# A bitonic key sort whose cross-partition stages are turned on TensorE, in a four-layer graph network kernel

**Profile.** How to read it: one execution, slowest core, us unless ns; L and a number is a source line. 1 busy time by engine, 2 the same in 40 slices (tenths; PEclk the granted TensorE clock), 3 DMA queues, 4 the chain that set the end, 5 groups by cost and what they waited for, 6 DMA issues and landing times.

```text
span 3050.3 us, 43434 instructions
## 1 busy us (share of the span) xinstructions
PE 1921.7 (63%) x15828; PEld 1417.0 (46%) x15828; DVE 2389.9 (78%) x4179; ACT 688.4 (23%) x1353; POOL 1235.4 (41%) x1034
## 2 busy tenths in 40 slices
PE   6500799999988944333333333333367499989992
PEld 5400455554545623333233223222345498889882
DVE  7999755232799866888888888988733899999994
ACT  3100344210016501111111111111112244434440
POOL 0000300330003006777777777777764000006993
PEclk9755799999799955555555555555568699999996
DMA  1000211233221004555555555555531000000001
GB/s 46 0 0 0 83 77 81 77 95 136 90 114 41 11 14 116 153 152 152 152 152 154 145 148 153 144 151 142 153 91 27 1 2 2 2 2 24 2 2 43
DMA packets 156711, 238.69 MB, mean 78 GB/s; under 512 B 68034, under 2 KB 85076, under 8 KB 154125
## 3 DMA queue, kind: packets, MB, share of 16 engines
q10 hardware_dynamic: 58176, 105.93, 10.9%
q0 software_dynamic: 32576, 59.60, 8.6%
q1 hardware_dynamic: 65805, 71.03, 7.0%
HBM read 152.80 MB, written 83.65 MB: 78 GB/s over the span
## 4 chain that ended last, share of the span: by engine, by line
PE 33%; POOL 28%; DVE 20%; issue 12%; DMA 5%; ACT 1%; POOLq 0%; SPq 0%; ACTq 0%; DVEq 0%
POOL shared L607 21%; POOL T L635 7%; PE bank L775 7%; PE bank L1037 5%; PE bank L1030 4%; PE bank L899 4%; DVE sort_memory L1447 3%; PE bank L778 3%; DVE sort_memory L1448 3%; PE bank L751 2%; DMA shared<-table,idx 2%; DMA idx<-m_dram 2%; PE bank L691 1%; PE bank L693 1%; DVE sort_memory L1434 1%
## 5 line engine op out<-in xcount | busy, mean ns | idle before, releaser
L607 POOL DMA_INDIRECT shared<-table,idx x808 | 814.1, 1008 | 406.5 <-issue 237.7
L858 PE MATMUL bank<-ident,shared 128*128 128x128 f32 x808 | 225.3, 434 | 665.6 <-DMA shared<-table,idx 665.6
L635 POOL DMA_INDIRECT T<-row_scan,last_row x50 | 259.4, 5188 | 726.0 <-DMA row_scan<-T 711.4
L858 PEld LDWEIGHTS bank<-ident,shared 128*128 128x128 f32 x808 | 144.4, 217 | 746.2 <-DMA shared<-table,idx 741.4
L1642 DVE TENSOR_TENSOR_SCAN shared<-shared,bank 128x512 f32<-128x512 f32 x202 | 258.5, 1280 | 171.4 <-PE bank L858 133.5
L1037 PE MATMUL bank<-shared,R 128*128 128x216 f32 (+1 forms) x1500 | 344.5, 360 | 0.0
L1211 ACT ACTIVATE shared<-bank 128x512 f32<-128x512 f32 x202 | 120.6, 597 | 943.2 <-PE bank L866 935.4
L1862 DVE TENSOR_TENSOR R<-R,doubled_memory 99x1368 bf16<-99x1368 bf16 x350 | 298.6, 853 | 0.0
L1030 PE MATMUL bank<-R 99*128 99x75 bf16 x6300 | 279.9, 200 | 24.8 <-issue 14.4
L1030 PEld LDWEIGHTS bank<-R 99*128 99x128 bf16 x6300 | 256.4, 99 | 73.6 <-issue 47.5
L1307 ACT ACTIVATE shared<-bank 128x450 f32<-128x450 f32 x350 | 195.8, 562 | 297.9 <-PE bank L1030 296.5
(11 more groups left out here) (351 smaller groups left out, 2969.5 us busy)
## 6 DMA issues: line engine op xcount, KB each, us to landing
shared<-restart_max ACTq DMA_DIRECT2D x202, 256.0 KB, 3.7
scan<-shared ACTq DMA_DIRECT2D x202, 256.0 KB, 3.4
shared<-count_dram SPq DMA_DIRECT2D x10, 2812.5 KB, 9.9
count_dram<-shared SPq DMA_DIRECT2D x7, 2812.5 KB, 8.6
shared<-table,idx POOLq DMA_INDIRECT x808, 3.5
idx<-m_dram SPq DMA_DIRECT2D x202, 2.0 KB
T<-keep_rows SPq DMA_DIRECT2D x2, 1575.0 KB
row_scan<-T SPq DMA_DIRECT2D x12, 256.0 KB, 3.1
```

Source lines behind the costliest of these rows:

```text
L607: pool.indirect_dma_start(rows[:, s, j, :], None, table_dram, bass.IndirectOffsetOnAxis(ap=idx[s][:, j:j + 1], axis=0))\
L635: pool.indirect_dma_start(whole_rows[:, t, :], None, row_scan, bass.IndirectOffsetOnAxis(ap=last_row[:, t:t + 1], axis=0))\
L858: mm = pe.transpose(bank[s][:, j:512:4], rows[:, s, j, :], ident[:, :])
```

**Starting point.**

| | before |
|---|---|
| median of 3 runs | 3,060.06 us (3,055.92 to 3,062.81) |
| the profiled execution, its time | 3,052.2 us |
| its span | 3,050.3 us |
| TensorE busy | 1,921.7 us, 63% |
| VectorE busy | 2,389.9 us, 78% |
| ScalarE busy | 688.4 us, 23% |
| GpSimd busy | 1,235.4 us, 41% |
| granted TensorE clock, mean | 0.734 |

**Computes.**

```python
edge_index = jnp.stack([src, dst])
x = _layernorm(x + _L0_gnn_ref(x, edge_index, ...), axis=-1)   # nodes, nbr = both directions
                                                               # order = lexsort((nbr, nodes)); complex layer, twice
x = _layernorm(x + _L1_gnn_ref(x, edge_index, ...), axis=-1)   # normalised segment_sum
x = _layernorm(x + _L2_gnn_ref(x, edge_index, ...), axis=-1)   # segment_max of differences, then a dense block
x = _layernorm(x + _L3_gnn_ref(x, edge_index, edge_weight, ...), axis=-1)   # weighted segment_sum
```

**Modification.** Only the first sort changes. The keys are seen as 7 blocks of 128 by 128 (896 columns of the 1,024; 103,125 edges fit in them). Stages of stride under 128 run along the rows. From the eighth round on, each round first has its blocks transposed on TensorE into PSUM, so that the stages across partitions run along rows too, and is then transposed back: 20 turns in all, each in two halves of 4 and 3 blocks. The last turn back lays the keys out as before, in 1,024 columns. The stages next to a turn are cut in the same halves. A stage that reads PSUM first copies the upper keys to SBUF. Whole-block signs replace the sign products of each stage.

TensorE's queue gets, for each turn, the transposes, then two of the 39 pair parts, then a number of 128 by 512 bf16 products whose result nobody reads (209 in all: 13 after most turns into the row form, 0 to 22 after the others).

```diff
--- before.py
+++ after.py
@@ -78,6 +78,10 @@
 EPS = 1e-5
 STAGES = [(k, s) for k in range(1, SORT_BITS + 1) for s in range(k - 1, -1, -1)]
 LAST = len(STAGES) % 2
+KB = 7
+TURNS = 2 * (SORT_BITS - KB)
+BLOCKS = -(-E // (P * P))
+HALF_A, WIDTH = 4 * P, BLOCKS * P
 WORK = [3 if s >= 10 else 2 for _, s in STAGES]
 SORTED_FIRST = 20
 DONE = sum(WORK[:SORTED_FIRST])
...
@@ -345,6 +350,7 @@
         a_ready, a_taken = sem("a_ready"), sem("a_taken")
         v_ready, v_taken = sem("v_ready"), sem("v_taken")
         dve_step = sem("dve_step")
+        keys_sorted, keys_turned = sem("keys_sorted"), sem("keys_turned")
         firsts_ready, firsts_stored = sem("firsts_ready"), sem("firsts_stored")
         looking, landed = sem("looking"), sem("landed")
         ends_found, ends_stored, ends_before = sem("ends_found"), sem("ends_stored"), sem("ends_before")
@@ -710,7 +716,18 @@
             pe.wait_ge(coef_ready, 1)
             pe.wait_ge(a_taken, AJ["h1i", G - 1] + 1)
             pe.wait_ge(neg_ready, 1)
-            for j, part in pair_parts:
+            def turn_keys(n):
+
+                source = keys[sum(1 for k, s in STAGES if k < KB + 1 + n // 2 or (k == KB + 1 + n // 2 and n % 2 and s >= KB)) % 2]
+                for half in range(2):
+                    pe.wait_ge(keys_sorted, 2 * n + (2 if n == TURNS - 1 else half + 1))
+                    b = bank[4 + 2 * (n % 2) + half]
+                    for i in range(4 if half == 0 or n == TURNS - 1 else BLOCKS - 4):
+                        block = source[:, 4 * half + i:SF:8] if n == TURNS - 1 else source[:, (4 * half + i) * P:(4 * half + i + 1) * P]
+                        mm = pe.transpose(b[:, i * P:(i + 1) * P], block, ident[:, :])
+                    mm.then_inc(keys_turned, 1)
+
+            def pair_part(j, part):
                 b = a_bank(("pair", j, part))
                 if part:
                     pe.wait_ge(a_taken, AJ["pair", j, part - 1] + 1)
@@ -722,6 +739,21 @@
                     for above in range(part):
                         mm = pe.matmul(o, neg_ident[:, :], split_pair[above][:, t, :], start=False, stop=above == part - 1)
                 mm.then_inc(a_ready, 1)
+
+            def stay_busy(n, count):
+
+                b = bank[4 + 2 * ((n + 1) % 2)]
+                for _ in range(count):
+                    pe.matmul(b[:, :], iota_bf[:, :], split_pair[0][:, 0:2, :].rearrange("p t f -> p (t f)"), start=True, stop=True)
+
+            for n in range(TURNS):
+                turn_keys(n)
+                own = pair_parts[2 * n:2 * n + 2]
+                for j, part in own:
+                    pair_part(j, part)
+                if n < TURNS - 1:
+                    stay_busy(n, 3 * (KB if n % 2 else n // 2 + 1) - 4 * len(own))
+            assert len(pair_parts) <= 2 * TURNS
 
 
             pe.wait_ge(firsts_ready, 2)
@@ -1366,6 +1398,9 @@
             step(dve.tensor_copy(bit_sign[:, 0:7], pint[:, 1:8]))
             step(dve.tensor_scalar(bit_sign[:, 0:7], bit_sign[:, 0:7], -2.0, 1.0, ALU.mult, ALU.add))
             step(dve.tensor_tensor(pair_sign[:, 1:7], bit_sign[:, 1:7], bit_sign[:, 0:6], ALU.mult))
+            step(dve.tensor_scalar(pair_sign[:, 0:1], bit_sign[:, 0:1], -1.0, None, ALU.mult))
+            step(dve.tensor_scalar(pair_sign[:, 7:8], bit_sign[:, 6:7], -1.0, None, ALU.mult))
+            step(dve.memset(keys[1][:, WIDTH:SF], PAD_KEY))
 
 
             dve.wait_ge(funcs_ready, 3)
@@ -1463,8 +1498,125 @@
 
                     flip_partitions(new, bit_sign[:, k - 9:k - 8])
 
-            for j in range(len(STAGES)):
-                exchange(j, False)
+            turns = [0]
+
+            def paired(view, stride):
+                v = view.rearrange("p (b two s) -> p b two s", two=2, s=stride)
+                return v[:, :, 0, :], v[:, :, 1, :]
+
+            def least_and_most(source, target, in_psum=False, half=0):
+                (lo, hi), (new_lo, new_hi) = source, target
+                if in_psum:
+
+                    kept = other_key[:, 512 * (half or 0):512 * (half or 0) + 512]
+                    if len(hi.shape) == 3:
+                        held = kept[:, 0:hi.shape[1] * hi.shape[2]].rearrange("p (b s) -> p b s", s=hi.shape[2])
+                    else:
+                        held = kept[:, 0:hi.shape[1]]
+                    step(dve.tensor_copy(held, hi))
+                    hi = held
+                dve.tensor_tensor(new_lo, lo, hi, ALU.min).then_inc(dve_step, 1)
+                dve.tensor_tensor(new_hi, lo, hi, ALU.max).then_inc(dve_step, 1)
+                steps[0] += 2
+
+            def keep(source, target):
+                dve.tensor_copy(target, source).then_inc(dve_step, 1)
+                steps[0] += 1
+
+            def exchange_blocks(s, left, right, out, half=None, in_psum=False):
+
+                def of(j):
+                    return (left if j < 4 else right)[:, (j % 4) * P:(j % 4 + 1) * P]
+
+                def to(j, n=1):
+                    return out[:, j * P:(j + n) * P]
+
+                if s == 2 * KB + 2:
+                    least_and_most((left[:, 0:3 * P], right[:, 0:3 * P]), (to(0, 3), to(4, 3)), in_psum, half)
+                    keep(of(3), to(3))
+                elif s == 2 * KB + 1:
+                    if half != 1:
+                        least_and_most(paired(left, 2 * P), paired(to(0, 4), 2 * P), in_psum, half)
+                    if half != 0:
+                        least_and_most((of(4), of(6)), (to(4), to(6)), in_psum, half)
+                        keep(of(5), to(5))
+                else:
+                    if half != 1:
+                        least_and_most(paired(left, P), paired(to(0, 4), P), in_psum, half)
+                    if half != 0:
+                        least_and_most((of(4), of(5)), (to(4), to(5)), in_psum, half)
+                        keep(of(6), to(6))
+
+            def flip(view, by=-1.0):
+                step(dve.tensor_scalar(view, view, by, None, ALU.mult))
+
+            def signs_in_blocks(keys_now, k):
+
+                if k == 1:
+                    flip(keys_now[:, 0:WIDTH].rearrange("p (b two s) -> p b two s", two=2, s=2)[:, :, 0, :])
+                elif k < KB:
+                    flip(keys_now[:, 0:WIDTH].rearrange("p (b four s) -> p b four s", four=4, s=2 ** (k - 1))[:, :, 1:3, :])
+                else:
+                    lo, hi = paired(keys_now[:, 0:WIDTH], P // 2)
+                    flip(lo, bit_sign[:, 0:1])
+                    flip(hi, pair_sign[:, 0:1])
+
+            def signs_of_half(keys_now, k, half):
+
+                cols = slice(0, HALF_A) if half == 0 else slice(HALF_A, WIDTH)
+                if k < 2 * KB:
+                    return [(keys_now[:, cols], pair_sign[:, k - KB:k - KB + 1])]
+                if k == 2 * KB and half == 0:
+                    even, odd = paired(keys_now[:, cols], P)
+                    return [(even, bit_sign[:, 6:7]), (odd, pair_sign[:, 7:8])]
+                if k == 2 * KB:
+                    return [(keys_now[:, 4 * P:5 * P], bit_sign[:, 6:7]), (keys_now[:, 5 * P:7 * P], pair_sign[:, 7:8])]
+                if k == 2 * KB + 1:
+                    return [(keys_now[:, P:3 * P] if half == 0 else keys_now[:, 5 * P:6 * P], -1.0)]
+                if k == 2 * KB + 2:
+                    return [(keys_now[:, 2 * P:4 * P] if half == 0 else keys_now[:, 4 * P:6 * P], -1.0)]
+                return [(keys_now[:, 0:4 * P], -1.0)] if half == 0 else []
+
+            for j, (k, s) in enumerate(STAGES):
+                old, new = keys[j % 2], keys[1 - j % 2]
+                across_blocks, in_rows = s >= 2 * KB, k == SORT_BITS and s < KB
+                width = SF if in_rows else WIDTH
+                stride = 2 ** (s if s < KB else s - KB)
+                if s == k - 1 and k <= KB:
+                    signs_in_blocks(old, k)
+                from_psum = k > KB and (s == k - 1 or s == KB - 1)
+                turned_next = (k > KB and s == KB) or (KB <= k < SORT_BITS and s == 0)
+                if not from_psum and not turned_next:
+                    if across_blocks:
+                        exchange_blocks(s, old[:, 0:HALF_A], old[:, HALF_A:WIDTH], new)
+                    else:
+                        least_and_most(paired(old[:, 0:width], stride), paired(new[:, 0:width], stride))
+                    dve.wait_ge(dve_step, steps[0])
+                    continue
+                left, right = old[:, 0:HALF_A], old[:, HALF_A:width]
+                if from_psum:
+                    n = turns[0]
+                    turns[0] += 1
+                    left, right = bank[4 + 2 * (n % 2)][:, 0:HALF_A], bank[5 + 2 * (n % 2)][:, 0:width - HALF_A]
+                    if s == 2 * KB + 2:
+                        dve.wait_ge(keys_turned, 2 * n + 2)
+                        exchange_blocks(s, left, right, new, in_psum=True)
+                        dve.wait_ge(dve_step, steps[0])
+                        continue
```

(15 more changed lines are left out.)

**Predicted.** Bound by the first sort on VectorE up to about 303 us: 283 us before against 253 after (238 with gaps, 5 waiting for turns, 10 for TensorE), 30 us less, so 3,030 us, 8 in 10 between 3,017 and 3,046.

**Outcome.** Change in run time: -1.3%.

| | before | after |
|---|---|---|
| median | 3,057.99 us | 3,016.39 us |
| the profiled execution, its time | 3,052.2 us | 3,015.74 us |
| its span | 3,050.3 us | 3,013.9 us |
| the first sort, from its first sign product (28.89, 29.53 us) to the cast behind it (302.72, 264.19 us) | 273.8 us | 234.7 us |
| VectorE busy in the sort | 265.5 us | 212.2 us |

The ratio after to before is 0.9865, with a 95% interval from 0.9833 to 0.9898: about 41 us faster (31 to 51). One run of the changed kernel took 3,185.46 us at a mean granted clock of 0.662, against 0.753 in the other three (3,013.72 to 3,017.03 us); it counts in the median of four above and is left out of the ratio. The forecast was 3,030 us, 30 us faster, with 3,017 to 3,046 as its range: the direction was right, the size too small.

The account below looks back on a forecast made before the run.

Parts of the forecast that it names:

- VectorE's sort sets the end: First sort, up to about 303 us: TensorE waits 190.4 us for it, and all that follows shifts with its 30 us.
- The price of each operation: VectorE operations in the first sort: 1.04 ns an element over some 160 ns, summing to 231 us after the change.
- records and gaps add up to the sort's length: First sort on VectorE: busy sum plus gaps gives its length, 276 to about 283 us before, 231 to 238 after.
- turns cost 15 us of waits: VectorE in the sort: 20 turns wait perhaps 5 us, and first turns wait 10 us for TensorE's pair products.
- the unread products should keep the clock up: TensorE during the sort, after the first turns: unread products keep it near three quarters busy and the clock mostly up.
- a clock of 0.50 in the sort was the way to a loss: TensorE in the sort: products and pairs take twice as long, TensorE becomes the limit, kernel near 3,075 us; slower 0.05.

**Why the prediction was right about the direction and wrong about the size.**

**Main cause of the measured outcome.** The first sort is the only work on the path from 29 to 303 us, and it became 39.1 us shorter on VectorE: from 273.8 to 234.7 us in the traces. VectorE has 53.3 us less to do in it (busy 265.5 before, 212.2 after) and gives 14.2 us back in waits for transposes. All that follows starts as much earlier: 38.5 us at the first build of layer one, 36.4 us at the end of the profiled span, 41 us (31 to 51) in the timed runs. Half of it is the turning: with the stages kept at 1,024 columns the sort took 254.7 us, 19.1 less than before. The other half, 20.0 us, is the narrowing to 896 columns that came with the new layout; narrowing without turning wasn't run.

**That VectorE's sort sets the end: right.** The sort's end moved by 38.5 us and the rest moved with it, by 33.9 us at the gathers and 36.4 at the end; TensorE still waits for the end of the sort, 11.8 us.

**The price of each operation, as 1.04 ns an element over some 160 ns: right.** 448, 256 and 192 elements were put at about 625, 425 and 360 ns; the records show 625, 426 and 354. Their sum was put at 231 us and is 232.4; before, it was put at 276 and is 276.3 (with 12 copies, where the trace has 10).

**That records and gaps add up to the sort's length: this step failed.** The prediction added 7 us of gaps to the sum of the records on both sides: 283 us before and 238 after, without waits. But the records overlap where an operation doesn't wait for the one before. Before, the records sum to 276.3 us and VectorE's busy time is 265.5: 10.8 us overlap, and 8.3 us of gaps make 273.8. After, 232.4 us of records are 212.2 us of busy time: some 20.3 us overlap; 8.3 us of gaps and 14.2 of waits make 234.7. The new sort has more independent operations next to each other. It has 194 pairs instead of 125, as each half has a pair of its own, and some 40 more neighbours that don't wait (a copy, a sign product or the other half's first operation behind an operation of this half), each worth about 0.083 us; the shuffles, combines and sign products that it replaces each waited for the one before. So the overlap grew by some 9.6 us, and the term was taken as nil. Nearly all of it came with the turning: with the stages kept at 1,024 columns the records overlap by 19.7 us already. The other errors, 1.1 us on the records and 0.8 on the waits, nearly cancel: 30 + 9.6 - 1.1 + 0.8 is, within 0.2, the 39.1 us measured. That the overlap is real time was shown by putting a wait between each minimum and its maximum: same operations, record lengths the same to 0.01 us, and the sort took 257.0 us, 0.12 us more for each of the 194 pairs. The error could be seen ahead of any run: the prediction's way of adding gives 283 us for the kernel before, whose sort runs from 28.9 to 302.7 us, 273.8.

The Trainium skill, Perfetto Trace Analysis, section Optimizing Scalar/DVE Operations, says that half of the fixed part of an operation's profiled latency, the acknowledgement of its write, overlaps with the next operation. The traces agree that part of a record overlaps: the maximum starts 0.54 us after a minimum whose record is 0.62 us long. VectorE: DVE Perf Modes in the Trainium skill, section The DRAIN you can't avoid, has a chain of eight copies that takes the same time with a semaphore after each as with one at the end, and says too that a next operation that is not held starts earlier. The pairs here go with the second: 0.12 us a pair is what the wait costs, and the measurement decides.

**That turns cost 15 us of waits, 10 of them behind the pair parts and 5 on the turns: right.** The trace has 14.2 us, 3.2 on the turns and 11.0 before the five turns that follow short stretches, where TensorE first works through two pair parts (its own products for layer one) of 2 to 3 us each. With no pair part in those stretches the waits fell to 3.2 us, the sort to 223.7 us, and the kernel took 3,000.89 us. At a granted clock of 0.50 the second turn then cost VectorE 0.22 us instead of 3.65, so the wait was the queue and not the turn. A turn itself is nearly hidden: four transposes take 0.66 us at clock 1.00, while VectorE sorts the other half.

**That the unread products should keep the clock up, and that a clock of 0.50 in the sort was the way to a loss: half right.** With the products the clock's mean in the sort is 0.87, without them 0.78. But the gain didn't hang on them: without any of the 209 products the sort took the same 234.7 us and the kernel 3,012.04 us. The lower clock lengthened some waits by 2.4 us in all, at most 0.5 us at a turn, and the queue without products shortened others by 2.6. What a clock of 0.50 throughout would do stays open, as the mean in the changed sort never came under 0.78. (The prediction names 76 and 45 us at full clock for the unread products and the pair parts; it is the other way round, some 45 for the products and 76 for the pair parts.) The kernel with the change and without the products can't be told apart in time (ratios to the kernel before 0.9865 and 0.9863).

The 30 us and the 41 us differ by little more than the interval's half width. The 39.1 against 30 us of the sort is what the traces resolve, and that is where the error sits: in the overlap of records.

**What to carry to other kernels.**

Take an engine's time from the starts in the timeline, or from its busy time in a window, and not from the sum of record lengths: on VectorE each operation that didn't wait for the one before was worth about 0.12 us here, and a rewrite that changes how many such neighbours there are changes the time by more than its gaps. Add up the kernel before in the same way first: if the sum misses its measured length, as 283 missed 273.8 us, a term is missing. When TensorE gets work of another engine's critical path, what stands in front of it in the queue is what costs: put the filling work behind turns with a long stretch after them. Before adding unread products to hold a clock, ask which waits a lower clock would lengthen and which ones the products themselves lengthen in the queue; here the two were 2.4 and 2.6 us.

**What the runs showed of the hardware that was not expected.**

- A wait between two independent operations of VectorE costs 0.12 us (0.66 us from start to start instead of 0.54, at 448 f32 elements), with record lengths unchanged at 0.62 to 0.63 us.
- An f32 transpose of 128 by 128 costs TensorE half of what an f32 product of as many columns does. At clock 1.00 the chain of waits counts 0.45 us for four transposes; at the lower clock just before, one product of 256 columns, which shows as two records, took 0.85 us:

```profile
70.33 0.85 PE bank L736 x2
...
73.51 0.45 PE bank L727 x4
```

At clock 1.00 such a product starts 0.43 us after the one before, by the timeline of the same turn:

```profile
72.48 0.59 PE L736 MATMUL bank<-coef,T 128*128 128x256 f32 x2
72.92 0.59 PE L737 MATMUL bank<-coef,T 128*128 128x256 f32 x2
```

- The granted clock rose within the second turn's queue: it is 0.50 from 68 to 70 us, 0.65 from 70 to 72 and 1.00 from 72 to 74, after TensorE had been idle for 26.5 us and then busy from 66.8 us on. With pair parts and transposes and no unread product between them, the mean was 0.76 to 0.89 in the windows of 20 us from 80 to 240 us.
